# One set of statistics for the two norms ahead of the experts, an earlier bias table, a shorter gate sum

## What was changed

1. Steps p6 to p9 go. Step p4 computes two sets of values from one mean and variance v: v(1 + 1e-5) + 1e-10, whose power of -0.5 takes x to XH directly, and v + 1e-5, whose power takes x to XN. XH is written first (p5), XN after it (p6), with a factor `dev` that takes logits of XH to logits of XN.
2. Moe0 turns XH alone, and its logits come from it, multiplied by `dev`.
3. The second half's `head lg` of moe0 comes after p6 in the list, and in the first half `hq v hg` of the next attention comes after p6.
4. b2all is sent after the first half's stacks and before the second half's.
5. In moe0 the layer's input is weighted at once (step `zc`), and the biases are added behind y2.
6. The mLSTM's running sum takes row[3] and subtracts row[1] in one scan; step g2 goes.

```diff
-moe0.0: head lg wt h00 h01 h02 h03 h10 h11 xe2 h12 ... h13 bias xe3 y0
+att3.0: ... p5 p6 att3.1: hq v hg moe0.0: head lg wt h00 h01
+h02 h03 h10 h11 xe2 h12 ... h13 zc xe3 y0 ... y2 bias
...
-                use("a", "xt")
...
             for hf in range(2):
+                if hf:
+                    for h2 in range(2):
+                        sp.wait_ge(norm_done[h2], NORM["ffn2"] + 1)
+                    sp.dma_start(b2all, b2_in).then_inc(b2_loaded, 16)
                 restack(sp, k_parts, 7 + 3 * hf, parts[0], PARTS_B, k6[hf], stacked_k[hf])
                 restack(sp, q_parts, 7 + 3 * hf, parts[1], PARTS_A, q6[hf], stacked_q[hf])
-            for hf in range(2):
-                sp.wait_ge(norm_done[hf], NORM["ffn2"] + 1)
-            sp.dma_start(b2all, b2_in).then_inc(b2_loaded, 16)
...
-                if part == "n2" or part in ("p4", "p8"):
+                if part == "n2":
                     rsqrt(T)
+                if part == "p4":
+                    pool.wait_ge(var_ready, seen(var_ready))
+                    for k in range(2):
+                        pool.tensor_tensor(RS[:, T * k:T * (k + 1)], VE[:, T * k:T * (k + 1)], mhalf[:, 0:T], ALU.pow)\
+                            .then_inc(rstd_ready, 1)
...
-                        if l == 0:
-                            turn_tiles(at["a", "xt"], XN[:, hf, :, :])
                         turn_tiles(at["a", "xh"], XH[:, hf, :, :])
...
-                    last = dve.tensor_tensor(row[3], row[3], row[1], ALU.subtract)
-                elif stage == 2:
-                    begin()
-                    last = dve.tensor_tensor_scan(row[0], row[3], row[3], 0.0, ALU.add, ALU.bypass)
+                    last = dve.tensor_tensor_scan(row[0], row[3], row[1], 0.0, ALU.add, ALU.subtract)
...
+                elif stage < 4:
+                    begin()
+                    last = norm_stage(stage - 2, x, xn)
+                elif stage == 4:
+                    begin()
+                    dve.tensor_scalar(VE[:, 0:T], mv[:, :, 1], 1.0 + 1e-5, 1e-10, ALU.mult, ALU.add)
+                    dve.tensor_scalar(VE[:, T:2 * T], mv[:, :, 1], 1e-5, None, ALU.add).then_inc(var_ready, 1)
+                    return
                 else:
-                    begin()
-                    last = norm_stage((stage - 2) % 4, *((x, xn) if stage < 6 else (xn, xh)))
...
+                    k = stage - 5
+                    dve.wait_ge(rstd_ready, seen(rstd_ready))
+                    for t in range(T):
+                        last = dve.tensor_scalar((xh, xn)[k][:, t, :], x[:, t, :], mv[:, t, 0:1], RS[:, T * k + t:T * k + t + 1],
+                                                 ALU.subtract, ALU.mult)
+                    if k == 0:
+                        last.then_inc(norm_done[hf], 1)
+                        return
+                    settle(dve.tensor_tensor(dev[hf][:, :], VE[:, 0:T], RS[:, 0:T], ALU.mult))
+                    settle(dve.tensor_tensor(dev[hf][:, :], dev[hf][:, :], RS[:, T:2 * T], ALU.mult))
                     return
...
+                if part == "zc":
+                    for t in range(T):
+                        last = dve.tensor_scalar(znew[:, t, :], z[:, t, :], csum[hf][:, t:t + 1], None, ALU.mult)
+                    settle(last)
+                if part == "bias" and name == "moe0":
+                    dve.wait_ge(bias_ready, seen(bias_ready))
+                    settle(dve.tensor_tensor(znew, znew, bias3[hf], ALU.add))
```

More of the change, by code:

```diff
@@ L71 @@
 s12 s13 s14 ffn1.0: y4 u6 att1.1: s15 scores ffn1.0: y5 y6 att1.1: soft v0 v1 v2 v3 v4 ffn1.0: last n0 att1.1: v5
[L72 to L80, removed]
@@ L81 @@
-n3 ffn2.1: u1 u2 u3 t3 att3.0: hx ffn2.1: y0 u4 att3.0: hq v hg ffn2.1: u5 y1 u6 u7 y2 att3.0: gate ffn2.1: u8 u9
+ffn1.0: n1 att1.1: v6 v7 v8 v9 v10 v11 v12 v13 v14 v15 ffn1.0: n2 n3 att1.1: body2 tail att2.0: hx hg flog g0 g1 g3
+ffn1.1: hx att2.0: g4 ffn1.1: hl t0 t1 t2 u0 u1 att2.0: g5 ffn1.1: y0 u2 att2.0: em ffn1.1: y1 u3 att2.0: cols rows0
+ffn1.1: y2 u4 y3 u5 att2.0: rows1 sc0g0 ffn1.1: y4 u6 att2.0: sc1g0 rows2 ffn1.1: y5 y6 last n0 n1 n2 att2.0: val0g0
+rows3 val1g0 sc0g1 sc1g1 ffn1.1: n3 att2.0: out0 mv0 val0g1 val1g1 out1 mv1 m0 m1 m2 att2.1: hx hg flog g0 g1
@@ new lines @@
+att2.0: m3 att2.1: g3 att2.0: m4 att2.1: g4 g5 em cols rows0 rows1 att2.0: m5 n0 n1 n2 n3 ffn2.0: hx att2.1: sc0g0
+sc1g0 rows2 val0g0 ffn2.0: hl t0 t1 att2.1: rows3 val1g0 sc0g1 sc1g1 out0 mv0 val0g1 val1g1 ffn2.0: u0 t2 att2.1:
+out1 mv1 m0 ffn2.0: u1 u2 u3 t3 att2.1: m1 ffn2.0: y0 att2.1: m2 m3 ffn2.0: u4 u5 att2.1: m4 ffn2.0: y1 u6 u7
+att2.1: m5 ffn2.0: y2 att2.1: n0 n1 n2 ffn2.0: u8 att2.1: n3 ffn2.0: u9 y3 u10 ffn2.1: hx ffn2.0: u11 y4 u12 ffn2.1:
+hl t0 ffn2.0: u13 y5 att3.0: k ffn2.0: u14 u15 y6 ffn2.1: t1 ffn2.0: y7 last n0 n1 n2 ffn2.1: u0 t2 ffn2.0: n3
@@ L82 @@
+ffn2.1: u1 u2 u3 t3 att3.0: hx ffn2.1: y0 u4 att3.0: hq v hg ffn2.1: u5 y1 u6 u7 y2 att3.0: gate ffn2.1: u8 u9
 att3.0: off0 diag0 diag1 ffn2.1: y3 att3.0: off1 diag2 ffn2.1: u10 att3.0: diag3 ret0 off2 diag4 diag5 ret1 ffn2.1:
@@ L85 @@
 ffn2.1: y6 att3.0: ret6 ret7 tok3 rn0 rn1 rn2 rn3 rn4 rn5 rn6 rn7 ffn2.1: y7 last n0 n1 att3.0: px ffn2.1: n2
[L86 to L99, removed]
@@ L100 @@
-h10 h11 xe2 h12 h13 bias xe3 y0 moe3.1: head moe3.0: h20 moe3.1: lg moe3.0: h21 h22 h23 moe3.1: wt moe3.0: y1 h30
-h31 h32 h33 y2 y3 last moe3.1: h00 h01 h02 h03 h10 h11 xe2 h12 h13 bias xe3 y0 h20 h21 h22 h23 y1 h30 h31 h32 h33 y2
-y3 last
+att3.0: pl p0 ffn2.1: n3 att3.0: p1 p2 p3 p4 att3.1: hx k att3.0: p5 p6 att3.1: hq v hg moe0.0: head lg wt h00 h01
+h02 h03 h10 h11 xe2 h12 att3.1: gate off0 diag0 diag1 off1 diag2 moe0.0: h13 zc xe3 y0 h20 h21 att3.1: diag3 moe0.0:
+h22 att3.1: ret0 off2 diag4 diag5 moe0.0: h23 y1 h30 att3.1: ret1 moe0.0: h31 h32 h33 att3.1: tok0 off3 diag6 diag7
@@ new lines @@
+ret2 moe0.0: y2 bias att3.1: off4 diag8 diag9 ret3 tok1 off5 diag10 diag11 ret4 off6 diag12 moe0.0: y3 last att3.1:
+diag13 ret5 tok2 off7 diag14 diag15 ret6 moe0.0: tail att3.1: ret7 tok3 rn0 rn1 rn2 rn3 rn4 rn5 rn6 rn7 moe1.0: head
+lg att3.1: px pl p0 p1 p2 p3 p4 moe1.0: wt h00 h01 h02 h03 h10 h11 att3.1: p5 moe1.0: h12 att3.1: p6 moe1.0: h13
+moe0.1: head lg moe1.0: bias y0 y1 moe0.1: wt moe1.0: xe2 moe0.1: h00 h01 h02 h03 h10 h11 moe1.0: xe3 moe0.1: xe2
+h12 h13 zc xe3 y0 h20 h21 h22 h23 y1 h30 h31 h32 h33 y2 bias y3 moe1.0: h20 h21 moe0.1: last tail moe1.0: h22 h23
@@ new lines @@
+h30 h31 moe1.1: head lg moe1.0: h32 moe1.1: wt moe1.0: h33 y2 y3 last moe1.1: h00 h01 moe1.0: tail moe1.1: h02 h03
+h10 h11 xe2 h12 h13 bias xe3 y0 moe2.0: head moe1.1: h20 moe2.0: lg moe1.1: h21 h22 h23 moe2.0: wt moe1.1: y1 h30
+h31 h32 h33 y2 y3 last moe2.0: h00 h01 moe1.1: tail moe2.0: h02 h03 h10 h11 xe2 h12 h13 bias xe3 y0 moe2.1: head
+moe2.0: h20 moe2.1: lg moe2.0: h21 h22 h23 moe2.1: wt moe2.0: y1 h30 h31 h32 h33 y2 y3 last moe2.1: h00 h01 moe2.0:
+tail moe2.1: h02 h03 h10 h11 xe2 h12 h13 bias xe3 y0 moe3.0: head moe2.1: h20 moe3.0: lg moe2.1: h21 h22 h23 moe3.0:
@@ L103 @@
+wt moe2.1: y1 h30 h31 h32 h33 y2 y3 last moe3.0: h00 h01 moe2.1: tail moe3.0: h02 h03 h10 h11 xe2 h12 h13 bias xe3
+y0 moe3.1: head moe3.0: h20 moe3.1: lg moe3.0: h21 h22 h23 moe3.1: wt moe3.0: y1 h30 h31 h32 h33 y2 y3 last moe3.1:
+h00 h01 h02 h03 h10 h11 xe2 h12 h13 bias xe3 y0 h20 h21 h22 h23 y1 h30 h31 h32 h33 y2 y3 last
 """
@@ L283, in plan @@
         if kind == ("moe", "head"):
-            if name == "moe0":
-                use("a", "xt")
             use("a", "xh")
@@ L937, in moe_logits @@
                 l = int(name[3])
-                turn, which = turns[name, hf, "d", "logits"], "xt" if l == 0 else "xh"
-                pe.wait_ge(act_drained, turns[name, hf, "a", which].drained)
+                turn = turns[name, hf, "d", "logits"]
+                pe.wait_ge(act_drained, turns[name, hf, "a", "xh"].drained)
                 if (l, hf) == (0, 0):
                     mm(bank(turn)[:, T * E3:(T + L3) * E3], sm("ones"), sm("g3w"), start=True, stop=True)
-                tokens(turn, (XT if l == 0 else turned)[:, hf, :], sm("g3w")[:, l * E3:(l + 1) * E3], E3)
+                tokens(turn, turned[:, hf, :], sm("g3w")[:, l * E3:(l + 1) * E3], E3)
             def blocks_turned(turn, src, ring):
@@ L1587, in projected @@
                     last = residual("att3", hf, gates3[hf])
-                else:
-                    begin()
-                    last = norm_stage((stage - 2) % 4, *((x, xn) if stage < 6 else (xn, xh)))
[L1591 to L1595, removed]
+                elif stage < 4:
[6 more added lines that the diff above has]
+                    return
+                else:
+                    k = stage - 5
[8 more added lines that the diff above has]
+                    settle(dve.tensor_tensor(dev[hf][:, :], dev[hf][:, :], RS[:, T:2 * T], ALU.mult))
                     return
@@ L1917, in _ @@
                         dve.tensor_copy(gsum[:, :], BANK[turn.bank][:, T * E3:(T + L3) * E3])
```

(7 more changed lines are left out.)

## The computation

```python
def _layernorm(x, axis=-1, eps=1e-05):
    return (x - mean(x)) / sqrt(var(x) + eps)

# layer 3, after its attention has been added to x
x = x + tanh(g_ffn[3]) * moe_stack(_layernorm(x))

def moe_stack(x):
    for l in range(4):
        logits = x @ rw[l] + rb[l]
        vals, idx = top_k(softmax(logits), 2); vals = vals / vals.sum()
        xhat = (x - mean(x)) * rsqrt(var(x) + 1e-5)
        xe = xhat[None] * g[l] + b[l]                 # one input for each of 4 experts
        y = gelu(xe @ w1[l] + b1[l]) @ w2[l] + b2[l]
        x = sum_over_experts(comb * (x + y))
    return x

# in layer 2's attention (mLSTM), a running sum of the log gates
log_f = log_sigmoid(fg); cs = cumsum(log_f)
```

## Baseline

| | before |
|---|---|
| median of three runs | 769.33 us |
| profiled execution | 768.26 us, span 766.5 us |
| mean granted TensorE clock | 0.919 |
| PE busy | 660.9 us, 86% |
| DVE busy | 471.5 us, 62% |
| ACT busy | 293.0 us, 38% |
| POOL busy | 131.8 us, 17% |

### One profiled run, no edit

One profiled execution on the slowest core, in us unless ns is written; L12 is line 12 of the kernel. 1 busy time (PEld: TensorE's weight loads), 2 busy tenths in 40 slices (PEclk: granted clock), 3 DMA queues, 4 the chain that ended last, 5 costly groups with the idle time before them and its releaser, 6 DMA issues.

```text
span 766.5 us, 11968 instructions
## 1 busy us (share of the span) xinstructions
PE 660.9 (86%) x4634; PEld 465.8 (61%) x4634; DVE 471.5 (62%) x1372; ACT 293.0 (38%) x534; POOL 131.8 (17%) x145
## 2 busy tenths in 40 slices
PE   4589999899685798599999964996699999999997
PEld 2577767476443555355666643575477767767776
DVE  5456778328699656547686568536862585674632
ACT  2347767425021354232222320732523344343431
POOL 4300001005041100201000001400242042241510
PEclk9658999999987899799999986899789999999999
DMA  4730004220000001300011002200000200300000
GB/s 132 164 78 2 1 2 155 97 123 1 0 1 0 1 0 29 136 1 1 2 41 42 1 1 69 69 2 1 0 2 1 110 1 1 111 1 1 2 15 14
DMA packets 12008, 27.07 MB, mean 35 GB/s; under 512 B 816, under 2 KB 10288, under 8 KB 10800
## 3 DMA queue, kind: packets, MB, share of 16 engines
q1 hardware_dynamic: 11808, 26.17, 10.7%
q10 hardware_dynamic: 144, 0.13, 0.1%
HBM read 19.38 MB, written 0.52 MB: 26 GB/s over the span
## 4 chain that ended last, share of the span: by engine, by line
PE 52%; DVE 16%; ACT 2%; issue 1%; POOL 1%; DVEq 0%; ACTq 0%
PE bank L875 52%; DVE V L1335 3%; POOL RS L609 1%; DVE arena L1811 1%; DVE W_scratch L1943 1%; DVE V L1625 1%; DVE XN L1625 1%; DVE arena L1905 1%; DVE st L1328 1%; DVE base L1961 1%; DVE hidden L1796 0%; DVE XN L1335 0%; DVE st L1616 0%; ACT L823 0%; DVE mv L1331 0%
## 5 line engine op out<-in xcount | busy, mean ns | idle before, releaser
L712 ACT ACTIVATE hidden<-bank,small 128x512 f32<-128x512 f32 x154 | 105.6, 687 | 129.2 <-PE bank L875 129.2
L875 PEld LDWEIGHTS bank<-arena,hidden 128*128 128x128 f32 x1024 | 119.5, 194 | 10.4 <-issue 9.1
L875 PE MATMUL bank<-arena 128*128 128x512 f32 (+1 forms) x288 | 123.5, 571 | 1.9 <-DVE arena L1905 1.2
L609 POOL TENSOR_TENSOR RS<-VE,mhalf 128x4 f32<-128x4 f32 (+1 forms) x24 | 28.0, 1166 | 543.0 <-DVE VE L1621 291.9
L875 PE MATMUL bank<-arena,hidden 128*128 128x128 f32 x1024 | 120.1, 277 | 0.0
L875 PE MATMUL bank<-XT,W_scratch 128*128 128x512 f32 x200 | 98.1, 628 | 0.0
L1943 DVE SCALAR_TENSOR_TENSOR W_scratch<-bank,comb,W_scratch 128x128 f32<-128x128 f32 x128 | 36.0, 344 | 79.8 <-PE bank L875 79.7
L875 PEld LDWEIGHTS bank<-arena 128*128 128x128 f32 (+1 forms) x288 | 50.3, 187 | 53.2 <-issue 47.8
L875 PEld LDWEIGHTS bank<-W_scratch,hidden 128*128 128x128 f32 x560 | 66.6, 192 | 20.2 <-issue 12.9
L875 PE MATMUL bank<-W_scratch,hidden 128*128 128x128 f32 x560 | 69.2, 277 | 7.1 <-DVE hidden L1796 4.1
L875 PEld LDWEIGHTS bank<-XT,W_scratch 128*128 128x128 f32 x200 | 37.3, 201 | 37.0 <-issue 32.1
(11 more groups left out here) (237 smaller groups left out, 993.0 us busy)
## 6 DMA issues: line engine op xcount, KB each, us to landing
arena<-w_dram SPq DMA_DIRECT2D x4, 2048.0 KB, 7.9
W_scratch<-w_dram SPq DMA_DIRECT2D x1, 3072.0 KB, 10.1
q<-hidden SPq DMA_DIRECT2D x12, 128.0 KB
W_scratch<-w_dram SPq DMA_DIRECT2D x1, 1536.0 KB, 6.7
k<-W_scratch SPq DMA_DIRECT2D x12, 128.0 KB
q<-W_scratch SPq DMA_DIRECT2D x12, 128.0 KB
W_scratch<-w_dram SPq DMA_DIRECT2D x1, 1344.0 KB, 9.5
small<-small_dram SPq DMA_DIRECT2D x1, 1319.5 KB, 14.4
```

What stands on the lines that cost most here:

```text
L609: pool.tensor_tensor(RS[:, 0:n], VE[:, 0:n], mhalf[:, 0:n], ALU.pow).then_inc(rstd_ready, 1)
L712: act.activation(dst, src, func, **kw).then_inc(act_drained, 1)
L875: return pe.matmul(dst, lhsT, rhs, start=start, stop=stop, is_transpose=turn or None, skip_group_check=True)
```

## Forecast, written ahead of the run

The vector engine's norm chain was taken to set the time between attention 3 and the first expert layer; 3 + 6.7 + 1 + 0.5 + 0.5 - 1.2 = 10.5 us, so 769.3 - 10.5 = 758.8 us, range 754 to 764.

## Timing with the edit

The edit saved 1.6% of the run time.

| | before | after |
|---|---|---|
| median | 770.77 us (six runs, 768.16 to 772.72) | 757.34 us (six runs, 756.31 to 760.40) |
| ratio | | 0.9835, 95% interval 0.9805 to 0.9866 |
| span of the profiled execution | 766.5 us | 755.8 us |
| mean granted TensorE clock | 0.919 | 0.923 |
| PE busy | 660.9 us | 657.6 us |

The kernel became 1.65% faster. The two traces differ by 10.7 us, which is 1.4% and inside the interval. They are level up to the second half's norm ahead of attention 3, at 460.44 us before and 460.64 us after. All of the difference arises between there and 570 us.

The account below looks back on a forecast made before the run.

Parts of the forecast that it names:

- The cause it named: Between attention 3 and the first expert layer, TensorE has too little other work and the vector engine's norm chain sets the time.
- First half, 3 us predicted: Norm before the first expert layer: XH written where XN stood, 7 us earlier, of which 3 us were taken as gain.
- Second half, 6.7 us for the earlier write: Second half's norm: XH written from 548.36 instead of 552.19, ending near 550 instead of 556.66; TensorE had idled 8.5 us for it.
- its sentence on the other outcome: Vector engine waits for bias sums, TensorE's packed stretch stalls and loses its clock: 770 us; within 1% 0.14, slower 0.02.
- The collision: Second half's XH write took 4.47 us beside GpSimd's bias sums, four times an undisturbed 1.13 us; escaping it belongs to the 6.7 us.
- Turns, 1 us predicted: Four fewer turns on TensorE in the second half, ahead of its packed stretch, give 1 us.
- Bias table and gate scan, 0.5 us each predicted: Earlier table load ends GpSimd's 12.5 us wait, though TensorE had work throughout: 0.5 us; shorter gate scan: 0.5 us.
- The loss of 1.2 us from sums that meet the extra write: The extra XN write and the next layer's bias sums meet nearer to TensorE's restart: minus 1.2 us.

## Afterwards

### Why the prediction was right, and where its terms were wrong

The prediction was 758.8 us, 10.5 us under the kernel before, with 754 to 764 us as its range; 757.34 us was measured, and the traces differ by 10.7 us. The cause it named was right. That the sum came so close is in part luck: its largest term was 2.2 us too large, four small terms that add up to 0.8 us measured nothing, and 2.8 us that the clock gave back were not in it.

**The main cause.** The whole gain is that the tensor the experts' first layer starts from, XH, is written from the first set of statistics, with no second set and no second power ahead of it. With the new norms alone the kernel took 758.35 us against 769.81 before, a ratio of 0.9854 (0.9837 to 0.9872). Its trace has the timings of the full change: 21.91 against 22.02 us from the norm ahead of the second half's attention 3 to the first expert activation, and 273.05 against 273.14 us from there to the end. With everything else of the change and the old norms the kernel took 769.52 us, a ratio of 0.9998 (0.9978 to 1.0018).

**First half, 3 us predicted: right.** From the norm ahead of the second half's attention 3 to the first expert activation it was 25.54 us before and 22.02 after, 3.5 us less. The vector engine's query work for the other half stayed ahead of the logits, as the prediction said, and so only about half of the 7 us by which XH ended earlier came through: from the end of XH to the first read of the logits it took 7.49 us, where it had taken 4.18 us.

**Second half, 6.7 us for the earlier write: the mechanism was right, the wait was misread.** The step said that TensorE idled 8.5 us for this write. The list of waits gave 12.9 us in two waits, the longer of 8.5 us, without saying when each was. TensorE's own order of time shows the second half's as 4.49 us, as it was busy until 552.2 us; the other, 8.45 us, ended at 477.41 us, in the first half. The write ended about 7 us earlier against the first expert activation, but products of the other half's next expert layer last until 549.0 us in the kernel after, and TensorE comes to XH no sooner. What came back as idle time was 4.5 us.

**What the sum left out: the clock, 2.8 us.** Behind the 4.49 us gap the granted clock had a mean of 0.63 over 9 us; without the gap it was 1.00. The 64 products that follow the logits fell from 9.02 to 7.39 us, and the turns with the logits ahead of them from 3.49 to 2.34 us. In the kernel before, with only GpSimd's sums held back until XH was written, those took 7.39 and 2.27 us. The prediction named the clock only as a danger, in its sentence on the other outcome, and gave it no credit.

**The collision.** The sum took the write of XH to be four times slower beside GpSimd's bias sums, and it was: 4.46 us. Of the 4.5 us of idle time, 3.35 came from this. When the sums were held until that write had ended, it took 1.11 us, TensorE's gap fell to 1.14 us, and the kernel took 764.28 us against 769.81, ratio 0.9933 (0.9906 to 0.9959). So in the second half the removed statistics add only some 1.1 us of 7.4 to that; 3.35 us is the write, which now runs ahead of the sums, and 2.8 us the clock.

**Turns, 1 us predicted: none.** One turn and the logits took 2.34 us at full clock, two turns and the logits 2.27 us. With the second half's two full norms put back, but XN still not turned, the stretch from the first expert activation to the end was 280.45 us, that of the kernel before (280.52).

**Bias table and gate scan, 0.5 us each predicted: none.** The kernel with these two and the moved bias sums, but the old norms, was within some 0.2% of the kernel before by its interval; the two were not measured apart. The step gave as its reason that TensorE had work throughout GpSimd's 12.5 us wait for the table. It hadn't: the wait lasts from 473.0 to 485.5 us, and TensorE stood idle until 477.41 us of it. But it idled for XH, and nobody waited for the table: with the table early GpSimd waited 12.23 us for the router weights instead.

**The loss of 1.2 us from sums that meet the extra write: none.** The meeting took place, the write of XN beside the sums lasting 4.55 us, but TensorE doesn't wait for XN there, and it ran 41.50 us packed behind it.

Together: 3.5 + 4.5 + 2.8 = 10.8 us, and 10.7 us between the traces. These parts are read from one trace of each kernel. The medians differ by more, 13.4 us, but 10.7 us is within their interval; the cause of the rest stays open.

### What to carry to other kernels

Read a gap of the busiest engine from its own instructions in order of time; a list of waits adds up waits of several places, and its longest need not be the one in question. What closes such a gap gives back more than the gap where the granted clock is low behind it: compare a group of equal products with the gap ahead of it and without, here 9.02 and 7.39 us. And when two engines slow each other, first ask which of the writes somebody waits for. One added wait that let the awaited write go first gave 5.5 us here, nearly half of what the rewritten norms gave.

### What the runs showed of the hardware

A write of four 128x128 tiles, f32, from SBUF to SBUF on the vector engine took 1.11 to 1.12 us alone and 4.46 to 4.55 us beside GpSimd's 128x512 bias products, in each of the five kernels where the two met; where the sums were held back it took 1.11 us. The four instructions took about 340 ns each alone. In the kernel before, with the sums beside them, they took from 990 to 1418 ns each, much like one GpSimd instruction's 1.04 to 1.27 us:

```profile
L1625 DVE TENSOR_SCALAR V<-XN,mv,RS x4: 990/1142/1418, 552.2 to 555.5; 128x128 f32<-128x128 f32 x4
```

This is the view of one tile's instructions: shortest, median and longest ns, first and last start. The Trainium skill ("SBUF — State Buffer", Who interferes with whom) says that the vector engine and GpSimd contend only over a pair of ports that they share, with an exclusive lock: for some kinds of vector instruction, whoever issues first holds the pair for its whole instruction, and the other blocks. The durations beside the sums agree, from 990 to 1418 ns against GpSimd's 1.04 to 1.27 us; which ports an instruction used, no run here shows.

GpSimd's small power of 128x4 did no such harm. In the kernel after, the first of the XH writes begins at 545.08 us and the last at 545.9, and they took 340 to 346 ns each, while GpSimd's two powers are shown from 543.96 us for 2.01 us:

```profile
543.96 2.01 POOL L665 TENSOR_TENSOR RS<-VE,mhalf 128x4 f32<-128x4 f32 x2 [15.84 <-DVE VE L1595]
```

So a GpSimd that the profile shows as busy didn't by itself slow the writes. Whether the size of its work or the kind of operation makes the difference was not separated, and spans on GpSimd are rough.

Behind TensorE's gap of 4.49 us each of the four turns of XH took 421 ns, and with no gap 273 ns. A gap of 1.14 us left the granted clock at 1.00 and the turns at 272 ns.
